# Reading expert numbers into TensorE's registers one at a time, and later

## The chip, the cores and the metric

The kernel runs on one core of one Trainium2 chip. The metric is the device time of one execution, in microseconds; the time of a kernel is the median of its runs.

## The reference

Sixteen blocks `x` (128 tokens of 256 features) go through attention over the features with 8 heads, and then through a layer in which each token goes to one expert of eight:

```python
q = xt @ Wq.T                          # xt: block with its axes swapped, 256 x 128
scores = scale * einsum('bhqd,bhkd->bhqk', qh, qh)
logits = (scores * cmask + (1 - cmask) * NEG) * rmask
ctx = einsum('bhqk,bhkd->bhqd', softmax(logits), qh)
h = transpose(ctx @ Wo.T)              # 2048 tokens x 256

expert, weight = first of top_k(h @ router_w.T, 2), its softmax share of the two
act = silu(h @ gate_w[expert].T) * (h @ up_w[expert].T)
out = x + weight * (act @ down_w[expert].T)
```

## The kernel before

The attention runs as a pipeline over steps `s` of 8 heads each: in step `s` TensorE makes scores for the row maxima of block `s`, scores for the exponentials of block `s - 2`, and products of the exponentials with the values (`apply_probs`) in two halves of four heads, the first half at head 6 of the same step, the second at head 1 of the next. The products are copied out of PSUM, turned, normalized, projected and routed. Tokens are then sorted by expert into 23 tiles of 128 (`NS = 23`); the first six (`ET = 6`) are filled from blocks 0 to 12 alone and are found before the last blocks are done, the other 17 later. Each tile is gathered from DRAM, turned (`turn_got`), multiplied with its expert's gate and up weights (`gate_up`), turned again (`turn_act`) and multiplied with the down weights (`down`). The products pick the expert's weights with a register of TensorE's queue, which `expert_of` loads from the number in SBUF. `keep_warm` issues products whose result nobody reads. Everything of TensorE stands in one instruction stream, so a load of a register holds its place between the matmuls around it.

Of the kernel before, what the change touches and what calls it, by code (L numbers as in the profile page):

```python
# [45 lines left out]
def adaln_ffn(nc, x, cond, wqT, woT, routerT, guT, dnT, out):  # L46
    B, D, T = x.shape
# [9 lines left out]
    NS = TOK // P + E - 1  # L57
# [9 lines left out]
    ET = NE - (E - 1)  # L67
# [6 lines left out]
    with ctx:  # L74
# [189 lines left out]
        def there(b):  # L264
            return 0 <= b < B
# [289 lines left out]
        def _(pe):  # L555
            t_ = nc.tensor

            def project_q(b):
                pe.wait_ge(x_in[b % NX], 16 * (b // NX + 1))
                if b == 0:  # L560
                    pe.wait_ge(wq_in, 16)
                elif b == 3:
                    pe.wait_ge(q_copied, q_count(1))
                elif b > 3:
                    pe.wait_ge(q_copied, q_count(b - 1))
                t_.matmul(q_home(b)[:, 0:T], wq_sb[:, :], x_sb[:, b % NX, :], start=True, stop=True).then_inc(q_done, 1)  # L566
# [11 lines left out]
            def keep_warm(n):  # L578

                for _ in range(n):  # L580
                    t_.matmul(bank[3][:, 0:P], ident[:, :], ident[:, :], start=True, stop=True)  # L581

            def turn_max(b):
                pe.wait_ge(max_lo_made, b + 1)
                pe.wait_ge(v_copied, b + 1)
                if b == 0:
                    pe.wait_ge(consts_made, 3)
                    pe.wait_ge(zeros_made, 1)
                to = bank[VM][:, :].bitcast(BF16)
                t_.transpose(to[:, 0:P], max_parts[:, b % 2, :], ident_b[:, :]).then_inc(max_turned, 1)  # L590

            def scores_for_max(b, h):
                k, n = b % NSTACK, NH * b + h
                if h == 0:
                    pe.wait_ge(stack_in[k], 16 * 12 * (b // NSTACK + 1))
                if n >= 2:
                    pe.wait_ge(max_done, n - 1)
                for q in range(NT):
                    mm = t_.matmul(bank[h % 2][:, q * T:(q + 1) * T], stack[k][0:ROWS, 0, h, q * P:(q + 1) * P],  # L599
                                   stack[k][0:ROWS, 1, h, :], start=True, stop=True)  # L600
                mm.then_inc(s1_done, 1)

            def scores_for_exp(b, h):
                k, n = b % NSTACK, NH * b + h
                if h == 0:
                    pe.wait_ge(max_in[b % 2], 16 * (b // 2 + 1))
                    pe.wait_ge(mask_in[k], 16 * (b // NSTACK + 1))
                if n >= 2:
                    pe.wait_ge(exp_done, n - 1)
                for q in range(NT):  # L610
                    mm = t_.matmul(bank[2 + h % 2][:, q * T:(q + 1) * T], stack[k][0:ROWS2, 0, h, q * P:(q + 1) * P],  # L611
                                   stack[k][0:ROWS2, 1, h, :], start=True, stop=True)
                mm.then_inc(s2_done, 1)

            def apply_probs(b, g):
                pe.wait_ge(exp_done, NH * b + HG * (g + 1))
                if g == 0:
                    pe.wait_ge(v_copied, b + 1)
                    if b > 0:
                        pe.wait_ge(pv_copied, b)  # L620
                for k in range(NT):
                    for c in range(HG):
                        mm = t_.matmul(bank[PV][c * VC:(c + 1) * VC, g * T:(g + 1) * T], v_sb[:, b % NV, k, HG * g + c, :],  # L623
                                       probs[:, HG * g + c, k, :], start=(k == 0), stop=(k == NT - 1))
                mm.then_inc(pv_done, 1)

            def turn_products(b):
                pe.wait_ge(pv_copied, b + 1)
                if b > 0:
                    pe.wait_ge(h_copied, b)  # L630
                for q in range(NT):
                    for g in range(NG):
                        mm = t_.transpose(bank[POST][:, (q * NG + g) * P:(q * NG + g + 1) * P],  # L633
                                          pv_sb[:, g, q * P:(q + 1) * P], ident[:, :])
                mm.then_inc(pvT_done, 1)
# [26 lines left out]
            def rank_early():  # L662
                pe.wait_ge(added, NE)
                pe.wait_ge(consts_made, 6)
                pe.wait_ge(max_done, NH * B)
                t_.matmul(bank[0][:, 0:NE * E], before[:, :], onehot[:, 0:NE, :].rearrange("p b e -> p (b e)"), start=True, stop=False)
                t_.matmul(bank[0][:, 0:NE * E], ones_b[:, :], earlier[:, 0:NE, :].rearrange("p b e -> p (b e)"), start=False, stop=True)
                t_.matmul(bank[0][:, T:T + E], ones_b[:, :], earlier[:, NE, :], start=True, stop=True).then_inc(ranks_done, 1)
# [25 lines left out]
            def expert_of(n):  # L694
                return pe.value_load(expert_i[0:1, n:n + 1], min_val=0, max_val=E - 1)
# [41 lines left out]
            experts = {}  # L737

            def first_experts():
                pe.wait_ge(experts_in, 16 * N_EXPERT_DMAS)  # L740
                pe.wait_ge(zeros_made, 2 + E // 2)
                pe.wait_ge(experts_found, 1)
                for n in range(2):
                    experts[n] = expert_of(n)

            for s in range(STEPS):
                for h in range(NH):
                    if there(s):
                        scores_for_max(s, h)
                    if there(s - 2):  # L750
                        scores_for_exp(s - 2, h)
                    elif s < 2 and h not in (2, 4):
                        keep_warm(2)
                    if h == 1 and there(s - 3):
                        apply_probs(s - 3, 1)
                        if s == B + 2:
                            keep_warm(3)
                    if h == 1 and there(s - 1):
                        turn_max(s - 1)
                    if h == 2:  # L760
                        if there(s + 3):
                            project_q(s + 3)
                    if h == 3 and s == B:
                        rank_early()
                    if h == 3 and there(s - 3):
                        turn_products(s - 3)
                        if s == B + 1:
                            table_early()
                        if s == B + 2:
                            keep_warm(4)  # L770
                    if h == 4 and there(s):
                        turn_values(s)
                    if h == 6 and there(s - 2):
                        apply_probs(s - 2, 0)
                        if s == B + 1:
                            first_experts()
                    if h == 5 and there(s - 3):
                        turn_context(s - 3)
                        if s == B + 2:
                            turn_got(0)  # L780
                            keep_warm(2)
                    if h == 0 and there(s - 4):
                        project_out(s - 4)
                    if h == 0 and s == B + 3:
                        gate_up(0, experts[0])
                        experts[2] = expert_of(2)
                        turn_got(1)
                        rank_late()
                        gate_up(1, experts[1])
                        experts[3] = expert_of(3)  # L790
                        turn_got(2)
                        turn_act(0)

            def tile_round(n):
                if n == ET:
                    gate_up(n - 1, experts[n - 1])
                if n < NS:
                    turn_got(n)
                if n != ET and n - 1 < NS:
                    gate_up(n - 1, experts[n - 1])  # L800
                if n == 3:
                    table_late()
                if n == ET:
                    pe.wait_ge(experts_found, 2)
                    experts[n] = expert_of(n)
                if n + 1 < NS and n + 1 != ET:
                    experts[n + 1] = expert_of(n + 1)
                if n - 2 < NS:
                    turn_act(n - 2)
                if n - 3 < NS:  # L810
                    down(n - 3, experts[n - 3])
# [497 lines left out]
```

## Time and profile before

| what | us |
|---|---|
| median of 3 runs | 223.22 |
| lowest and highest run | 222.63 and 223.38 |
| the profiled execution's own time | 224.01 |
| its span, first to last instruction in the trace | 222.3 |
| TensorE (PE) busy | 206.9 (93%) |
| VectorE (DVE) busy | 139.0 (63%) |
| ScalarE (ACT) busy | 129.2 (58%) |
| GpSimd (POOL) busy | 112.0 (50%) |
| TensorE's share of the chain of work that ended last | 80% |

In the profile a row of the timeline gives the start in us from the start of the span, the length in us, the engine, the line and the operation, written tile and read tiles, and the number of instructions that stand together; a bracket at its end gives the idle time of that engine just before, and what ended it. "issue" means that nothing the profile shows was waited for. PEld is TensorE's load of weights, which overlaps its matmuls. Loads of registers have no rows of their own. The granted clock of TensorE was 1.00 in every stretch from 138 to 200 us.

### The profile page before, as it was taken

The page shows a single profiled execution, that of the slowest core. Times are in us where ns is not written, and L with a number is a line of the kernel's source. Part 1 is how long each engine was busy: PE and PEld are TensorE (multiplying, and loading weights), DVE is VectorE, ACT ScalarE, POOL GpSimd, SP SyncE. Part 2 cuts the span into 40 slices and gives each one's busy share as a digit, 9 for nine tenths or more (in the row PEclk, how much of TensorE's full clock was granted, in tenths as well). Part 3 has the DMA queues.
Part 4 walks back from the last instruction along what each step waited for, and adds up shares of the span by engine and source line. Part 5 has one row for each costly group of instructions (what it writes and reads, how often), then busy time and mean ns, then how long its engine had stood idle before and what let it go on. Part 6 is the DMA issues. An engine that isn't in the chain of part 4 may idle for free.

```text
span 222.3 us, 5281 instructions
## 1 busy us (share of the span) xinstructions
PE 206.9 (93%) x1691; PEld 148.4 (67%) x1691; DVE 139.0 (63%) x374; ACT 129.2 (58%) x289; POOL 112.0 (50%) x199
## 2 busy tenths in 40 slices
PE   7899599999999999999999999989899999999970
PEld 6888257677677567767767675547577777777750
DVE  4789447787788687778878886863763233323330
ACT  2211357887878788878888978875433343434310
POOL 5785472663474474445430002327047777777642
PEclk9999859999999999999999999999999999999998
DMA  5777555879778879766787602017417555444110
GB/s 133 213 200 172 132 160 136 234 205 249 197 207 221 241 207 263 210 169 159 211 238 185 167 1 93 10 52 193 146 50 191 177 158 166 129 125 112 57 42 0
DMA packets 45130, 34.50 MB, mean 155 GB/s; under 512 B 6108, under 2 KB 43119, under 8 KB 45104
## 3 DMA queue, kind: packets, MB, share of 16 engines
q1 hardware_dynamic: 27040, 18.90, 31.4%
q10 hardware_dynamic: 15120, 7.04, 12.8%
q0 software_dynamic: 2944, 8.24, 12.8%
q8 instruction: 14, 0.23, 0.5%
q14 instruction: 12, 0.10, 0.2%
HBM read 16.91 MB, written 7.28 MB: 109 GB/s over the span
## 4 chain that ended last, share of the span: by engine, by line
PE 80%; SPq 6%; ACT 4%; issue 2%; POOL 2%; DMA 1%; ACTq 1%; DVE 1%; POOLq 1%
PE bank L623 14%; PE bank L712 12%; PE bank L611 12%; PE bank L599 11%; PE bank L731 4%; PE bank L733 4%; PE bank L644 4%; SPq L451 4%; PE bank L633 3%; PE bank L566 3%; PE bank L652 3%; PE bank L703 2%; PE bank L723 2%; PE bank L581 2%; ACT probs L843 2%
## 5 line engine op out<-in xcount | busy, mean ns | idle before, releaser
L992 DVE TENSOR_REDUCE row_max<-bank 128x2 f32<-128x512 f32 x128 | 84.2, 685 | 16.3 <-PE bank L599 15.8
L843 ACT ACTIVATE probs<-bank 128x512 f32<-128x512 f32 x128 | 75.7, 600 | 21.8 <-PE bank L611 17.1
L599 PE MATMUL bank<-stack 96*128 96x256 bf16 x256 | 50.3, 278 | 1.2 <-DMA stack<-parts 1.1
L611 PE MATMUL bank<-stack 99*128 99x256 bf16 x256 | 49.2, 277 | 1.3 <-issue 0.8
L623 PE MATMUL bank<-probs,v_sb 128*32 128x256 f32 x512 | 34.6, 388 | 0.2 <-ACT probs L843 0.2
L712 PE MATMUL bank<-gu_sb,gotT 128*128 x92 | 31.2, 462 | 0.3 <-ACT gotT L873 0.3
L599 PEld LDWEIGHTS bank<-stack 96*128 96x128 bf16 x256 | 21.9, 99 | 13.9 <-DVE row_max L992 5.8
L323 POOL TENSOR_TENSOR qm<-q_sb,cond_all 128x256 f32<-128x256 f32 x15 | 11.1, 742 | 39.4 <-ACT q_sb L828 35.8
L611 PEld LDWEIGHTS bank<-stack 99*128 99x128 bf16 x256 | 24.6, 99 | 7.4 <-ACT probs L843 2.1
L623 PEld LDWEIGHTS bank<-probs,v_sb 128*32 128x32 f32 x512 | 13.5, 110 | 13.2 <-issue 4.6
L712 PEld LDWEIGHTS bank<-gu_sb,gotT 128*128 128x128 f32 x92 | 15.9, 190 | 5.5 <-issue 0.4
L415 POOL DMA_INDIRECT out<-stack,put_i x15 | 14.9, 993 | 7.6 <-DVE stack L1027 4.3
L581 PE MATMUL bank<-ident 128*128 128x128 f32 x116 | 17.2, 289 | 1.6 <-POOL ident L307 1.6
L879 ACT ACTIVATE silu<-bank 128x176 f32<-128x176 f32 x23 | 7.3, 318 | 19.0 <-PE bank L712 19.0
L1022 DVE SCALAR_TENSOR_TENSOR act_sb<-silu,stack,bank 128x176 f32<-128x176 f32 x15 | 6.0, 397 | 19.7 <-ACT silu L879 19.7
L581 PEld LDWEIGHTS bank<-ident 128*128 128x128 f32 x116 | 15.6, 204 | 2.3 <-POOL ident L307 1.6
L873 ACT COPY gotT<-bank 128x256 f32<-128x256 f32 x23 | 8.6, 373 | 14.8 <-PE bank L703 14.8
L406 POOL DMA_INDIRECT stack<-rows_dram,take_i x15 | 14.5, 967 | 4.6 <-issue 4.6
L406 POOL DMA_INDIRECT got<-rows_dram,take_i x8 | 7.8, 979 | 14.4 <-DVE take_i L1228 7.9
L828 ACT COPY q_sb<-bank 128x256 f32<-128x256 f32 x16 | 5.9, 376 | 15.1 <-PE bank L566 15.1
L731 PE MATMUL bank<-dn_sb,actT 128*128 x46 | 13.7, 380 | 0.0
L733 PE MATMUL bank<-dn_sb,actT 128*128 x46 | 13.7, 379 | 0.0
(160 smaller groups left out, 299.1 us busy)
## 6 DMA issues: line engine op xcount, KB each, us to landing
stack<-parts SPq DMA_DIRECT2D x96, 64.0 KB, 2.6
stack<-parts ACTq DMA_DIRECT2D x96, 64.0 KB, 2.8
gu_sb<-in_guT SPq DMA_DIRECT2D x8, 352.0 KB, 4.1
x_sb<-in_x SPq DMA_DIRECT2D x16, 128.0 KB, 3.5
rows_dram<-in_x SPq DMA_DIRECT2D x4, 512.0 KB, 5.2
rows_dram<-h_sb SPq DMA_DIRECT2D x3, 530.0 KB, 4.1
cond_all<-in_cond SPq DMA_DIRECT2D x12, 128.0 KB, 4.2
dn_sb<-in_dnT SPq DMA_DIRECT2D x4, 256.0 KB, 4.4
```

Source lines behind the costliest of these rows:

```text
L323: g.tensor_tensor(qm[:, k, :], q_sb[:, b % NQ, :], cond_all[:, b % NCOND, :], ALU.mult).then_inc(qm_made, 1)
L406: g.indirect_dma_start(home(n, 0, ROW), None, rows, bass.IndirectOffsetOnAxis(ap=take_i[:, n:n + 1], axis=0)).then_inc(got_in[n], 16)
L415: g.indirect_dma_start(out_rows, bass.IndirectOffsetOnAxis(ap=put_i[:, n:n + 1], axis=0), home(n, XROW, ROW), None, bounds_check=TOK - 1, ...
L581: t_.matmul(bank[3][:, 0:P], ident[:, :], ident[:, :], start=True, stop=True)
L599: mm = t_.matmul(bank[h % 2][:, q * T:(q + 1) * T], stack[k][0:ROWS, 0, h, q * P:(q + 1) * P], stack[k][0:ROWS, 1, h, :], start=True, stop ...
L611: mm = t_.matmul(bank[2 + h % 2][:, q * T:(q + 1) * T], stack[k][0:ROWS2, 0, h, q * P:(q + 1) * P], stack[k][0:ROWS2, 1, h, :], start=True ...
L623: mm = t_.matmul(bank[PV][c * VC:(c + 1) * VC, g * T:(g + 1) * T], v_sb[:, b % NV, k, HG * g + c, :], probs[:, HG * g + c, k, :], start=(k ...
L712: mm = t_.matmul(bank[1 + m2][:, 0:I2], gotT[:, m2, k, :], gu_sb[:, k, bass.ds(e, 1), :].rearrange("p a i -> p (a i)"), start=(k == 0), st ...
L731: t_.matmul(bank[4 + m2][:, 0:T], actT[:, m2, 0, :], dn_sb[:, bass.ds(e, 1), :].rearrange("p a t -> p (a t)"), start=True, stop=False)
L733: t_.matmul(bank[4 + m2][:, 0:T], actT[:, m2, 1, :], dn2_sb[:, bass.ds(e, 1), :].rearrange("p a t -> p (a t)"), start=False, stop=True).th ...
L843: a.activation(probs[:, h, :, :].rearrange("p k t -> p (k t)"), bank[2 + h % 2][:, 0:NT * T], ACT.Exp, scale=float(DK) ** -0.5).then_inc(e ...
L992: v.tensor_reduce(row_max[:, b % 2, h, :], bank[h % 2][:, 0:NT * T].rearrange("p (q k) -> p q k", q=NT), AX.X, ALU.max).then_inc(max_done, 1)
```

## The change

Two loads of expert numbers, for tiles 0 and 1, stood behind the first half of the products with the values of the last block (step `B + 1`, head 6). Now one, for tile 0, stands behind the second half (step `B + 2`, head 1), where one of three dummy products is left. The number of each later tile is loaded one tile later in the stream, behind a `gate_up`, and each number once. Tile 6 and tile 7 were loaded in the same round; now each round from 3 on loads one.

```diff
@@ first_experts
                 pe.wait_ge(experts_found, 1)
-                for n in range(2):
-                    experts[n] = expert_of(n)
+                experts[0] = expert_of(0)
@@ the steps
                     if h == 1 and there(s - 3):
                         apply_probs(s - 3, 1)
                         if s == B + 2:
-                            keep_warm(3)
+                            first_experts()
+                            keep_warm(1)
...
                     if h == 6 and there(s - 2):
                         apply_probs(s - 2, 0)
-                        if s == B + 1:
-                            first_experts()
...
                     if h == 0 and s == B + 3:
                         gate_up(0, experts[0])
-                        experts[2] = expert_of(2)
+                        experts[1] = expert_of(1)
                         turn_got(1)
                         rank_late()
                         gate_up(1, experts[1])
-                        experts[3] = expert_of(3)
+                        experts[2] = expert_of(2)
                         turn_got(2)
                         turn_act(0)
@@ tile_round
                 if n == ET:
                     pe.wait_ge(experts_found, 2)
+                if n < NS:
                     experts[n] = expert_of(n)
-                if n + 1 < NS and n + 1 != ET:
-                    experts[n + 1] = expert_of(n + 1)
```

## Rows read from the trace of the kernel before

**Rows 1.** Timeline of all engines, around the place of the two loads

```profile
147.97 0.16 DVE L1160 TENSOR_SCALAR expert_i<-expert_f 1x6 int32<-1x6 f32 x1
...
149.88 0.39 PE L611 MATMUL bank<-stack 99*128 99x256 bf16 x2 [0.80 <-issue]
...
150.31 0.60 ACT L843 ACTIVATE probs<-bank 128x512 f32<-128x512 f32 x1 [1.33 <-PE bank L611]
```

**Rows 2.** The same timeline, behind the second half of the products

```profile
151.96 0.94 PE L581 MATMUL bank<-ident 128*128 128x128 f32 x6
...
152.10 0.69 DVE L1015 COPY pv_sb<-bank 128x512 f32<-128x512 f32 x1
...
152.84 0.66 PE L633 MATMUL bank<-ident,pv_sb 128*128 128x128 f32 x4
```

**Rows 3.** Timeline of TensorE alone, the round of tile 6

```profile
169.83 0.38 PE L703 MATMUL bank<-ident,got 128*128 128x128 f32 x2
170.05 0.38 PE L723 MATMUL bank<-ident,act_sb 128*128 128x128 f32 x2
```

## The prediction

> Where the change acts, TensorE's instruction stream bounds the kernel: TensorE carries 80% of the chain of waits. Behind the first half of the last block's products it stood idle for 0.80 us, ended by "issue", before the scores of head 7; the expert numbers had been there since 148.13 us, so what filled the gap was the pair of register loads, not their data. ScalarE had been idle for 1.33 us when those scores came, and the last exponentials, the second half of the products and all that follows hang on them, so the 0.80 us lies on the path [rows 1].
>
> The change takes both loads out of this gap and puts one behind the second half of the products. There the path runs through VectorE: the copy of the products begins at 152.10 us and takes 0.69, and the turn of the products begins 0.05 us behind it, while three dummy products cost TensorE 0.94 us, 0.31 each [rows 2]. One load, an estimated 0.40 us as half of the gap, and one dummy product make 0.71 us, against 0.76 from the end of the products to the end of the copy: the load is hidden. The later loads are as many as before. Even in the round of tile 6, which held two loads between L703 and L723, TensorE shows no idle time [rows 3], so single ones should be free too. The sum is a gain of 0.80 us, of which I count 0.75, as the new place has little to spare.
>
> The strongest way to slower: each number is now needed one round earlier, and if the products then paused 0.1 us for their addresses in 19 rounds, 1.9 us would be added and the time be 224.3 us.
>
> I predict 222.5 us, between 222.0 and 223.2, with chances of 0.52 for faster, 0.43 for the same and 0.05 for slower.

## The result, and the profile after

The change made the kernel faster by about half a per cent, and by more than was forecast.

| what | before | after |
|---|---|---|
| median of 14 runs each, us | 223.01 | 221.77 |
| lowest to highest run, us | 221.83 to 224.48 | 220.98 to 224.47 |
| ratio to the kernel before, 95% interval | | 0.9947 [0.9923, 0.9972] |
| span of the profiled execution, us | 222.3 | 220.0 |

The ratio is worth 0.0053 x 223.01 = 1.18 us, with an interval from 0.62 to 1.72; the medians alone differ by 1.24. The two spans differ by 2.3 us; that is more, and the last experiment shows why.

The timeline of the changed kernel, all engines, at the old place of the two loads (line numbers behind the change are up to 3 smaller than before):

```profile
146.76 0.16 DVE L1157 TENSOR_SCALAR expert_i<-expert_f 1x6 int32<-1x6 f32 x1
...
146.80 1.07 PE L623 MATMUL bank<-probs,v_sb 128*32 128x256 f32 x16
...
147.80 0.39 PE L611 MATMUL bank<-stack 99*128 99x256 bf16 x2
...
148.23 0.60 ACT L840 ACTIVATE probs<-bank 128x512 f32<-128x512 f32 x1 [0.46 <-PE bank L611]
```

These answer to [rows 1]. The scores of head 7 (L611) have no bracket any more: the idle 0.80 us is gone, and ScalarE waits 0.46 us for them instead of 1.33. From the start of the first-half products (L623) to the scores it is 147.80 - 146.80 = 1.00 us; before, the products began at 148.01, so it was 149.88 - 148.01 = 1.87. That is 0.87 us less: the idle 0.80 us, and 0.07 us by which the scores now begin ahead of the end of the products (1.07 us).

The same view at the new place of the load, which answers to [rows 2]:

```profile
148.88 1.07 PE L623 MATMUL bank<-probs,v_sb 128*32 128x256 f32 x16 [0.24 <-ACT probs L840]
...
149.91 0.48 PE L581 MATMUL bank<-ident 128*128 128x128 f32 x2
150.02 0.69 DVE L1012 COPY pv_sb<-bank 128x512 f32<-128x512 f32 x1
...
150.76 0.66 PE L633 MATMUL bank<-ident,pv_sb 128*128 128x128 f32 x4 [0.36 <-DVE pv_sb L1012]
```

The dummy product (L581) begins 1.03 us after the second-half products, with the load between them; it was 151.96 - 150.96 = 1.00 without. The turn of the products (L633) waits 0.36 us for VectorE's copy and begins 1.88 us after the products, the same as before (152.84 - 150.96). The load costs the path nothing here: from the second-half products to the first gate and up products it is 5.10 us in both kernels (156.06 - 150.96 and 153.98 - 148.88), so the whole 0.87 us lies ahead of them.

TensorE alone in the round of tile 6, the answer to [rows 3]: 0.22 us from one row to the next, as before, with one load between them instead of two.

```profile
166.40 1.35 PE L712 MATMUL bank<-gu_sb,gotT 128*128 x4
167.58 0.38 PE L703 MATMUL bank<-ident,got 128*128 128x128 f32 x2
167.80 0.38 PE L723 MATMUL bank<-ident,act_sb 128*128 128x128 f32 x2
```

The gate and up products (L712) stand ahead of them. In the kernel before:

```profile
168.64 1.35 PE L712 MATMUL bank<-gu_sb,gotT 128*128 x4
```

From there it was 170.05 - 168.64 = 1.41 us to the turn of the activations (L723) with two loads in a row, and it is 167.80 - 166.40 = 1.40 with one. So two loads in a row cost TensorE nothing at this place.

A second difference stands in the round of tile 3, where a load lies between the late table products (L690) and the turn of the activations (L723). Weight loads of TensorE there, first of the kernel before and then of the changed one:

```profile
161.90 0.45 PEld L690 LDWEIGHTS bank<-cols,lo_hot 128*128 128x128 bf16 x15 [0.20 <-issue]
162.53 0.20 PEld L723 LDWEIGHTS bank<-ident,act_sb 128*128 128x128 f32 x2 [0.18 <-issue]
```

```profile
159.82 0.45 PEld L690 LDWEIGHTS bank<-cols,lo_hot 128*128 128x128 bf16 x15 [0.20 <-issue]
160.28 0.20 PEld L723 LDWEIGHTS bank<-ident,act_sb 128*128 128x128 f32 x2
```

The 0.18 us idle ahead of L723 is gone. From the first matmul of L690 to that of L723 it is 0.66 us before and 0.49 after. In the other stretches behind the change the two traces agree: from the first gate and up products to L690 5.84 us in both, from L723 to the last products with the down weights 52.17 us in both, and from there to the end of the span 7.6 and 7.5. So the trace finds 0.87 + 0.17 = 1.04 us from the first changed instruction on.

### The profile page after: what moved, and what is told of

Read it like the earlier page. It is cut to its first block, busy times and chain, and to the rows that moved or that the text cites. A ratio compares the mean times of both kernels' runs of the same rounds, so it can differ in the third digit from the quotient of the medians.

```text
span 220.0 us, 5273 instructions
## 1 busy us (share of the span) xinstructions
PE 205.7 (94%) x1687; PEld 148.0 (67%) x1687; DVE 139.5 (63%) x374; ACT 129.7 (59%) x289; POOL 112.0 (51%) x199
## 4 chain that ended last, share of the span: by engine, by line
PE 83%; SPq 6%; POOL 2%; ACT 2%; issue 1%; DVE 1%; DMA 1%; POOLq 1%; ACTq 0%
PE bank L623 15%; PE bank L712 13%; PE bank L611 12%; PE bank L599 12%; PE bank L731 5%; PE bank L733 5%; PE bank L644 4%; SPq L451 3%; PE bank L566 3%; PE bank L633 3%; PE bank L652 3%; PE bank L703 2%; PE bank L723 2%; PE bank L581 2%; PE bank L574 2%
## 5 line engine op out<-in xcount | busy, mean ns | idle before, releaser
L611 PE MATMUL bank<-stack 99*128 99x256 bf16 x256 | 49.2, 277 | 0.3 <-ACT probs L840 0.2
L623 PE MATMUL bank<-probs,v_sb 128*32 128x256 f32 x512 | 34.8, 390 | 0.2 <-ACT probs L840 0.2
L712 PE MATMUL bank<-gu_sb,gotT 128*128 x92 | 31.2, 462 | 0.3 <-ACT gotT L870 0.3
L611 PEld LDWEIGHTS bank<-stack 99*128 99x128 bf16 x256 | 24.5, 99 | 6.5 <-ACT probs L840 2.5
L623 PEld LDWEIGHTS bank<-probs,v_sb 128*32 128x32 f32 x512 | 13.5, 110 | 13.2 <-issue 4.7
L712 PEld LDWEIGHTS bank<-gu_sb,gotT 128*128 128x128 f32 x92 | 15.9, 190 | 5.5 <-issue 0.4
L581 PE MATMUL bank<-ident 128*128 128x128 f32 x112 | 16.8, 290 | 1.6 <-POOL ident L307 1.6
L581 PEld LDWEIGHTS bank<-ident 128*128 128x128 f32 x112 | 15.2, 205 | 2.4 <-POOL ident L307 1.6
L343 POOL CAST max_parts<-row_max 128x16 bf16<-128x16 f32 x16 | 3.2, 197 | 21.2 <-DVE row_max L989 20.6
L731 PE MATMUL bank<-dn_sb,actT 128*128 x46 | 13.7, 380 | 0.0
```

Of the source, the lines that this page charges most:

```text
L712: mm = t_.matmul(bank[1 + m2][:, 0:I2], gotT[:, m2, k, :], gu_sb[:, k, bass.ds(e, 1), :].rearrange("p a i -> p (a i)"), start=(k == 0), st ...
L731: t_.matmul(bank[4 + m2][:, 0:T], actT[:, m2, 0, :], dn_sb[:, bass.ds(e, 1), :].rearrange("p a t -> p (a t)"), start=True, stop=False)
```

## The experiments

Two theories were set against each other. A: the place costs, each load takes the same half of the gap. B: two loads in a row cost, as work already handed to TensorE covers the first. The first two edits below are made to the changed kernel, the next two to the kernel before.

### The single load back at the old place

```diff
-                            first_experts()
-                            keep_warm(1)
+                            keep_warm(3)
...
                         apply_probs(s - 2, 0)
+                        if s == B + 1:
+                            first_experts()
```

> The changed kernel with its single load (tile 0) put back at the old place, behind the first half of the products, and three dummy products again; the later loads stay late. In the traces so far the scores of head 7 begin 1.87 us after the first-half products began with two loads between them (before), and 1.00 us with none (after). Theory A, the place is what costs and each load costs the same there: one load leaves 0.43 us of the 0.87, so 1.43 us from products to scores and a ratio near 0.998. Theory B, the number of loads in a row is what costs, as products already handed to TensorE cover one load but not two: 1.00 to 1.10 us, and the ratio of the whole change, 0.995 to 0.996.

Timeline of TensorE:

```profile
147.90 1.07 PE L623 MATMUL bank<-probs,v_sb 128*32 128x256 f32 x16
149.03 0.39 PE L611 MATMUL bank<-stack 99*128 99x256 bf16 x2
```

1.13 us from products to scores: 0.13 more than with no load and 0.74 less than with two. The ratio was 0.9942 [0.9907, 0.9976], which leaves A's 0.998 just outside; the trace is the clearer judge, and it decides for B, with 0.03 us more than the 1.10 that B allowed. The first load costs 0.13 us at the old place, the second 0.74.

### Two loads at the new place

```diff
-                experts[0] = expert_of(0)
+                for n in range(2):
+                    experts[n] = expert_of(n)
...
                         gate_up(0, experts[0])
-                        experts[1] = expert_of(1)
```

> The changed kernel with the loads of tiles 0 and 1 together at the new place, behind the second half of the products; the load of tile 1 behind the first gate and up products is gone. After the change, with one load, the dummy product begins 1.03 us after the second-half products began (1.00 before, with no load), and the turn of the products 1.88 us after them, both before and after. Theory A, loads at the new place are cheap: dummy product at 1.06 to 1.10 us, turn still at 1.88 us. Theory B, a second load in a row costs its full 0.8 us or more wherever it stands: dummy product at about 1.87 us, past the copy of the products, and the turn at about 2.15 us, so 0.27 us of the gain is lost; ratio near 0.996 against 0.995 (too near to tell by the time, the trace decides).

Timeline of all engines:

```profile
148.70 1.07 PE L623 MATMUL bank<-probs,v_sb 128*32 128x256 f32 x16 [0.24 <-ACT probs L840]
...
149.84 0.69 DVE L1012 COPY pv_sb<-bank 128x512 f32<-128x512 f32 x1
...
150.39 0.30 PEld L581 LDWEIGHTS bank<-ident 128*128 128x128 f32 x2 [1.10 <-issue]
150.40 0.48 PE L581 MATMUL bank<-ident 128*128 128x128 f32 x2 [0.63 <-issue]
...
150.72 0.60 PE L633 MATMUL bank<-ident,pv_sb 128*128 128x128 f32 x4
```

The dummy product begins 1.70 us after the products: the second load costs 0.67 us of TensorE here too, as B said, if less than the 0.84 it named. VectorE's copy runs to 150.53 and hides most of it: the turn begins 2.02 us after the products instead of 1.88, 0.14 us later and about half of what B gave. From the first-half products to the first gate and up products it is 153.87 - 146.62 = 7.25 us instead of 7.18, so 0.07 us of it is left on the path. The time, 0.9977 [0.9938, 1.0016], tells nothing between the theories; it does not even show that this kernel is faster than the one before.

### Six loads at the old place

```diff
-                for n in range(2):
+                for n in (0, 1, 0, 1, 0, 1):
                     experts[n] = expert_of(n)
```

> The kernel before with six loads in a row at the old place, of the numbers 0, 1, 0, 1, 0, 1, instead of two. Theory A, each load costs 0.43 us: the scores of head 7 begin 1.87 + 4 x 0.43 = 3.6 us after the products began, and the time is 1.7 us longer (ratio 1.008). Theory B, the first load is covered and each later one costs 0.87 us: 1.87 + 4 x 0.87 = 5.35 us, and 3.5 us longer (ratio 1.016). If it were neither, and the gap came from something that is there once (a wait, a first fetch of instructions), the time would stay within 0.3% and the gap near 1.9 us.

Timeline of TensorE, and then the busy time of the engines by stretch (the two numbers in front of DMA's GB/s are TensorE's granted clock and DMA's share):

```profile
147.95 1.07 PE L623 MATMUL bank<-probs,v_sb 128*32 128x256 f32 x16
152.47 0.60 PE L611 MATMUL bank<-stack 99*128 99x256 bf16 x2 [3.45 <-issue]
152.87 1.09 PE L652 MATMUL bank<-cx_sb,wo_sb 128*128 128x264 f32 x2
153.89 1.94 PE L623 MATMUL bank<-probs,v_sb 128*32 128x256 f32 x16
```

```profile
148.00:152.40 4.40, 1.02 (x17) 0.36 (x16) 0.21 (x3) 0.88 (x3) 3.10 (x3) 0.99 0.44 117
152.40:155.70 3.30, 3.23 (x20) 1.28 (x20) 0.81 (x6) 2.27 (x4) 2.66 (x3) 0.50 0.75 215
155.70:158.00 2.30, 2.30 (x22) 2.10 (x18) 1.33 (x4) 0.29 (x2) 0.17 (x1) 0.99 0.70 207
```

From products to scores it is 4.52 us, 2.65 more than with two loads: 0.66 us for each further load. That is midway between the two theories (0.43 and 0.87): each load beyond the second costs less than B's whole gap, more than A's half. The gap does not come from something that is there once. The ratio was 1.0181 [1.0115, 1.0247] over four runs, 4.0 us, more than the 2.65 us of the loads, as the long idle time had a second price: behind it TensorE ran at a granted clock of 0.50, the 1.2 GHz level, for 3.3 us. From the scores to the dummy products it took 155.75 - 152.47 = 3.28 us against 151.96 - 149.88 = 2.08 before, 1.20 us more. 2.65 + 1.20 = 3.85 us is close to the 4.0 us of the time.

### Only the later loads moved

```diff
-                        experts[2] = expert_of(2)
                         turn_got(1)
...
-                        experts[3] = expert_of(3)
+                        experts[2] = expert_of(2)
...
+                if n < NS:
                     experts[n] = expert_of(n)
-                if n + 1 < NS and n + 1 != ET:
-                    experts[n + 1] = expert_of(n + 1)
```

> The kernel before with only its later loads moved as in the change (tile 2 and on each one tile later, one in each round); the pair for tiles 0 and 1 and the three dummy products stay where they were. If the gain of the change lies in the pair alone, the scores of head 7 begin 1.87 us after the first-half products, as before, and the stretch from there to the first gate and up products stays at 8.05 us (before) and not 7.18 (after). In the round of tile 3 the turn of the second tile's activations began 0.66 us after the late table products in the two kernels whose later loads run a tile ahead (0.66 and 0.65) and 0.49 us in the three whose later loads do not. If the order of the later loads makes that, it is 0.49 here; if it is the number of instructions ahead of it, or chance, it may be 0.66. All in all at most 0.2 us against the kernel before, which one time can't show.

Timeline of TensorE:

```profile
162.29 0.56 PE L690 MATMUL bank<-cols,lo_hot 128*128 128x34 bf16 x16
162.78 0.41 PE L723 MATMUL bank<-ident,act_sb 128*128 128x128 f32 x2
```

With the pair left at the old place the scores begin 1.87 us after the products and the first gate and up products 8.05 us after them, as before. The 0.17 us in the round of tile 3 came with the later loads alone: 0.49 us. In all traces it is 0.66 and 0.65 us in the two kernels whose later loads run a tile ahead, and 0.49 to 0.52 in the other five profiles. Why is open: a load stands at that spot in either order, and the order of the loads, which number they read and how many of them stand ahead (four in the kernel before, three in the changed one) were not tried apart. A difference of about this size can also come without a known cause: with two loads at the new place the stretch behind, from L723 to the second of the down products (L733), took 0.79 us, and 0.68 in the kernel before and in the changed one. The single time (224.23 us, beside 223.36 of the kernel before) can't show 0.17 us.

### The changed kernel once more

Nothing altered.

> The changed kernel once more, nothing altered, for a second profile of it. In the pair of profiles at hand 1.21 us of the difference stand ahead of the first changed instruction: the early ranks began at 139.02 us before and 137.81 after, and at 138.92, 137.63 and 138.97 in the other three. If that is spread between executions, this profile may show any value between 137.5 and 139.2; if it belongs to the change, 137.8 again within 0.1. The stretch from the first-half products to the first gate and up products should be 7.18 us again in either case.

The products that rank the early tokens (L666) began at 139.63 us, against 137.81 in the first profile of the same kernel: 1.82 us apart, with the same instructions. The stretch from the products to the first gate and up products was 7.18 us in both, and L690 to L723 0.52 us (0.49). The dummy product behind the load began 1.06 us after the second-half products (1.03), and the turn 1.89 (1.88). So the 1.21 us by which the changed kernel led ahead of the change in the first pair of profiles is spread between executions, and no part of the gain. This execution took 223.61 us, beside 223.36 of the kernel before: one time of each tells nothing.

## Why the prediction was right in its direction and its cause, and too small

The main cause of the gain: two register loads in a row behind the first half of the last block's products held up TensorE's instruction stream on the path that sets the end. Without them there, the scores behind came 1.00 us after the products instead of 1.87. The second load of the pair was 0.74 us of these 0.87, the first 0.13: with a single load left at the old place it took 1.13 us. The measured ratio is 0.9947 [0.9923, 0.9972], 1.18 us; 1.04 us are found in the trace, well inside the interval of 0.62 to 1.72 us. The prediction's step that failed is the size of the gain: it counted 0.75 us for the pair and nothing for the later loads, and began from a median of three runs that was 0.21 us too high.

- **That the gap was the loads, not their data, and that it lay on the path: right.** The prediction read it from an idle time of 0.80 us that nothing but "issue" had ended: that is, the engine waited for nothing that the profile shows. With six loads instead of two the gap grew by 2.65 us, and the kernel by 1.8% [1.2%, 2.5%]. All behind it moved with it: from the first-half products to the first gate and up products the kernel before needs 156.06 - 148.01 = 8.05 us and the changed one 153.98 - 146.80 = 7.18.
- **That one load hides behind the second half of the products: it did, but not for the reason given, so this was partly luck.** The prediction priced a load at half of the gap, 0.40 us, and set it, with one dummy product at 0.31, against the 0.76 us until VectorE's copy of the products ends. At 0.66 us, what each further load cost in the row of six, its sum would have been 0.97 us, too long to hide. In fact the load delayed TensorE by only 0.03 to 0.06 us there in two profiles (1.03 and 1.06 us from products to the dummy product instead of 1.00), while a second load at the same place delayed it by 0.67 us more. Loads don't share a gap evenly: behind these products, which take 1.07 us, the first of a row is nearly free and each further one costs about 0.7 us (0.74 and 0.67 for a second, 0.66 each for a third to a sixth). The wrong price did no harm to the sum, as both loads left the gap.
- **That the later loads are free in either order: wrong.** The prediction went by the round of tile 6, where two loads in a row showed no idle time. That reading holds: it took TensorE 1.41 us from the gate and up products ahead of the two loads to the turn behind them, and 1.40 with one load. So the number of loads in a row does not decide alone; what stands ahead of them does too. But the prediction had no row of the round of tile 3, where TensorE's weight loads stood idle for 0.18 us behind the sixteen short products of the late table. With only the later loads moved this stretch fell from 0.66 to 0.49 us, so this part of the change gave 0.17 us. What makes the difference there is open.
- **The size: wrong, and here the forecast failed.** The pair was counted as the idle 0.80 us, less 0.05 for a tight new place. It gave 0.87: without the loads the scores begin 1.00 us after products that take 1.07, so 0.07 us of overlap come on top, and the 0.05 was not lost. The later loads were counted as nothing and gave 0.17. In sum that is 1.04 us in place of 0.75. The start was too high as well: the kernel before has a median of 223.01 us over 14 runs, not the 223.22 of 3. 223.01 - 1.04 = 221.97 us, just below the range, which began at 222.0. The last 0.20 us to 221.77 is no mechanism that a run shows: the runs of the kernel before spread from 221.83 to 224.48, and two profiles of the changed kernel lay 1.82 us apart ahead of the first changed instruction. The low end of the range left no room for that.
- **The way to slower, that products would pause for addresses of numbers loaded late: did not come about.** It was put at 1.9 us, for a time of 224.3 us (222.5 + 1.9 is 224.4). From the turn of the second tile's activations to the last products with the down weights it took 52.17 us in both kernels.
- **The two dummy products that went** were not tried alone. In the changed kernel the turn of the products to swapped axes waits for VectorE's copy; three dummy products, which took 0.88 us from their start to the turn in the kernel before, would have let it begin at 149.91 + 0.88 = 150.79 us instead of 150.76, by estimate 0.03 us.

The Trainium skill, "Perfetto Trace Analysis", section Sequencer Loop, says that an engine's sequencer pushes engine instructions into a queue but executes a control instruction itself. The traces agree with that if a register load is such an instruction: behind products of 1.07 us one load cost 0.13 or 0.03 us and each that followed directly about 0.7 us, and behind gate and up products and a turn even two cost nothing, as if a load delayed TensorE only once the work pushed ahead of it had run out. No trace here shows when an instruction is pushed, so this stays a reading.

## What to carry to other kernels

A register load in an engine's stream has no row of its own; it shows as idle time that "issue" ends. Put one at a time behind matmuls long enough to cover it, or where the engine waits for another one anyway. Two in a row cost the path 0.87 us behind products of 1.07 us, and nothing behind 1.4 us of gate and up products and a turn, so check what stands ahead of the loads. Read the idle time of the weight loads as well as that of the matmuls, in every round whose neighbours differ, and when a gain is about half a per cent, take its size from stretches between two fixed instructions, not from the difference of two spans.

## What the runs showed of the hardware that was not expected

The price of a load is not the same in a row: 0.13 us for the first and 0.74 us for the second at one place, 0.03 and 0.67 us at the other, and nothing for two in the round of tile 6. The gap of 3.45 us that six loads in a row made on TensorE had a price beyond its length: behind it the granted clock was 0.50 for 3.3 us, the lower of the two levels (1.2 GHz), and the work there took 3.28 us instead of 2.08; behind the gap of 0.80 us the clock had stayed at 1.00. The Trainium skill, "TensorE: Matmul & The Clock Gate", section "Part 1: The HAM clock gate", says that the engine's default state is throttled and that activity releases it; the trace of the kernel with six loads agrees, with 0.50 behind the idle time and 0.99 from 155.70 to 158.00 us.
